# A recommendation tower on one core: how many steps the mixing and the pair products follow a group's gather

## The chip, the cores and the metric

The kernel runs on one core of one Trainium2 chip (trn2), as one launch. The metric is the device time of the program in microseconds (us). Times given for a span are counted from the first to the last instruction that the profile shows.

## The reference, cut to what matters

For each of 512 samples, 26 rows of 64 numbers are taken from 26 embedding tables. They go through a projection and a layer norm, are mixed over the 26 features into 32 rows of 128, normed again, and multiplied pairwise; the lower triangle of the products goes through one more layer with a norm, and then through three dense layers.

```python
e = jnp.stack([tbl_0[ids[:, 0]], ..., tbl_25[ids[:, 25]]], axis=1)     # 512 x 26 x 64
x = layer_norm(dense_t @ Wd.T, gd, bd)
y = layer_norm(jnp.einsum('bnd,ed->bne', sparse_t, Ws), gs, bs)        # sparse_t is e
y = jnp.einsum('bne,pn->bep', y, Wsi)
y = layer_norm(y, gsi, bsi)
y = jnp.swapaxes(y, 1, 2)
T = jnp.concatenate([x[:, None, :], y], axis=1)                        # 512 x 33 x 128
Z = jnp.einsum('bnd,bmd->bnm', T, T)
Zflat = Z[:, TRIL_I, TRIL_J]
out = layer_norm(Zflat @ Wl.T, gl, bl)                                 # 384 of 512 columns are used
...
h = jnp.concatenate([z, r_dense_t], axis=1)
h = jnp.maximum(h @ W_top1 + b_top1, 0.0)
h = jnp.maximum(h @ W_top2 + b_top2, 0.0)
y = h @ W_top3
```

## The kernel before

Everything is fp32. The batch is cut into 4 rounds of 128 samples. A round has 26 tiles of 128 gathered rows, and its tiles come in 8 groups of 4, 4, 2, 4, 4, 2, 4 and 2 tiles (`STARTS`). GpSimd (POOL) issues one indirect DMA for each tile, in this order, 104 in all; a group of round t has to wait only for the transposes of the same group one round earlier.

Each engine runs its own program, written out by hand as a list of steps. Step (t, q) belongs to group q of round t: 32 steps, and then more steps that only finish what is left. Rounds 0 and 1 are unrolled, rounds 2 and 3 are one loop body run twice, and what follows is unrolled again. Engines meet only in semaphores, and each works through its list in order. What a step does for a group that was gathered some steps ago is set by lags. In the kernel before:

- TensorE (PE) in step q: `project` of group q-1 (L375, out of `emb_t`, into `ps_u`); `mix_features` of bank q-3 (L386, 8 short matmuls issued for the 16 samples of a bank, into `ps_y`); `turn_gathers` of group q (L367, transposes, into `ps_u`); `pairs` of bank q-5 (L399, 16 samples, into `ps_z`).
- ScalarE (ACT) in step q: squares of group q-1 (L618) and their root (L626); `copy_gathers` of group q (L611, `emb_t` out of `ps_u`); `root_y` of bank q-4 (L637); `square_y` of bank q-3 (L632).
- VectorE (DVE) in step q: `shift_y` of bank q-3 (L864); `invert_u` of group q-1 (L851); `invert_y` of bank q-4 (L875); `scale_u` of group q-1 (L857, writes `u_norm`, which the mixing reads); `scale_y` of bank q-4 (L881, writes `rows`, which the pair products read); `sum_y` of bank q-3 (L871).

`ps_u`, `ps_y`, `emb_t` and `y` have two buffers each. So `turn_gathers` of group q waits for `scale_u` of group q-2, which frees its half of `ps_u`. On DVE, `scale_u` stands behind `invert_y`, whose root ACT takes only after `copy_gathers` of the same step.

When a round's 8 banks of pairs are done, the rest of the round follows at steps counted from the round's start, all of it relative to `COPY_Z`: `copy_z` on ACT (L652) and `turn_z` on DVE (L889 to L909: a transpose of the pair products and their packing into `z_pack`); one step later `turn_pairs` (L413, transposes of `z_pack`) on PE; at two and three steps `interaction_layer` (L421, 5 chunks: 0 and 1, then 2, then 3, then 4); then `stats_l` and `scale_l` on DVE (L913 to L922); at four steps `turn_layer` (L428) on PE; at five and six `top1` (L439), at seven `top2` (L449). In a step of DVE, `turn_z` stands first. In a step of PE the order is: `project`, `interaction_layer` chunk 3, `mix_features`, `turn_pairs` chunks 0 to 3, `interaction_layer` chunks 0 and 1, then chunk 4, `turn_gathers`, `pairs`, and then the last chunk of `turn_pairs`, chunk 2 of the layer, `turn_layer`, `top1`, `top2`. `turn_z` of round t is due at q = 5 of round t+1, `turn_pairs` at q = 6, the layer at q = 7 and q = 0, `turn_layer` at q = 1, `top1` at q = 2 and 3, `top2` at q = 4.

For the last two rounds the top layers are written apart (`late_top1`, L467, `late_top2`, L483) into banks that the gathers no longer use; in the kernel before, the first of them stands behind `pairs` in the second step after the last gather group, and waits for the last `scale_u`.

Of the kernel before, what the change touches and what calls it, by code (L numbers as in the profile page):

```python
# [35 lines left out]
TOPK = (USED + DD) // 128  # L36


W_LAG = 3
Z_LAG = 5  # L40

COPY_Z = Z_LAG + GROUPS
TURN_Z = COPY_Z + 1
# [39 lines left out]
def dlrm_tower(nc, tbl, ids, base, ident, vecs, bs_row, ws_t, wsi_rows, places, slots, dense_t, wd_t, wl_chunks, picks, w1, w2, out):  # L83
# [4 lines left out]
    with ctx:  # L88
# [111 lines left out]
        def live(t):  # L200

            return not isinstance(t[0], int) or 0 <= t[0] + t[1] < ROUNDS
# [33 lines left out]
        def at(t, q, lag):  # L236

            return (t[0], t[1] + (q - lag) // GROUPS), (q - lag) % GROUPS
# [70 lines left out]
        def _(pe):  # L309
# [69 lines left out]
            def mix_features(t, m):  # L379

                pe.wait_ge(u_scaled, count(GROUPS, t, m + 1))
                wait(pe, y_shifted, count(BANKS, t, m - 1))
                parts = bank_parts(m)
                flat = ps_y[m % 2][:, :, :].rearrange("p b r -> p (b r)")
                for n, (tile, tt, lo, hi, b0, b1) in enumerate(parts):
                    mm = nc.tensor.matmul(flat[:, lo:hi], u_norm[:, tile, :], wsi[:, tt, b0:b1, :],  # L386
                                          start=(n == 0), stop=(n == len(parts) - 1), skip_group_check=True)
                mm.then_inc(y_mm, 1)

            def pairs(t, m):  # L390

                pe.wait_ge(y_scaled, count(BANKS, t, m + 1))
                if m == 0:
                    pe.wait_ge(x_placed, count(1, t, 1))
                    wait(pe, z_copied, count(1, t, 0))
                for b in range(BANK_B * m, BANK_B * (m + 1)):
                    quarter, bb = b % QUARTERS, b // QUARTERS
                    bank, cols = z_cols(bb)
                    mm = nc.tensor.matmul(ps_z[32 * quarter:32 * quarter + 32, bank, cols], rows[:, b, 2:P + 2],  # L399
                                          rows[:, b, 0:P + 1], start=True, stop=True)  # L400
                mm.then_inc(z_mm, 1)
# [14 lines left out]
            def interaction_layer(t, chunks):  # L416
                if chunks[0] == 0:
                    pe.wait_ge(zt_copied, count(2, t, 2))
                    pe.wait_ge(wl_scaled, CHUNKS)
                for c in chunks:  # L420
                    mm = nc.tensor.matmul(ps_p[:, :], z_t[:, c, :], wl[:, c, :], start=(c == 0), stop=(c == CHUNKS - 1))  # L421
                if chunks[-1] == CHUNKS - 1:
                    mm.then_inc(l_mm, 1)
# [30 lines left out]
            def late_top1(late, ks, chunks=range(H1 // 128)):  # L454

                r = LATE[late]
                if ks[0] == DENSE_K[0]:
                    pe.wait_ge(u_scaled, GROUPS * ROUNDS)
                    if chunks[-1] >= 2:
                        pe.wait_ge(y_shifted, BANKS * ROUNDS)  # L460
                    wait(pe, late_h1_ready, 4 * late)
                if ks[-1] == LAYER_K[-1]:
                    pe.wait_ge(lt_ready, r + 1)
                for c in chunks:
                    for k in ks:
                        kd = k - USED // 128
                        mm = nc.tensor.matmul(late_bank(c), w_top1[:, k, 128 * c:128 * (c + 1)],  # L467
                                              l_t[:, k, :] if kd < 0 else dense[:, kd, BT * r:BT * (r + 1)],
                                              start=(k == DENSE_K[0]), stop=(k == LAYER_K[-1]))
                    if ks[-1] == LAYER_K[-1]:  # L470
                        mm.then_inc(late_h1_mm, 1)
# [33 lines left out]
            def step(t, q):  # L505
                if (r := at(t, q, 1)) and live(r[0]):
                    project(*r)
                if r := due(t, q, LAYER[1]):
                    interaction_layer(r, (3,))
                if (r := at(t, q, W_LAG)) and live(r[0]):  # L510
                    mix_features(*r)
# [13 lines left out]
                if after(t, q, COPY_Z - 2):  # L525
                    late_top1(0, LAYER_K, (1,))
                if (r := at(t, q, Z_LAG)) and live(r[0]):
                    pairs(*r)
# [52 lines left out]
        def _(act):  # L581
# [25 lines left out]
            def copy_gathers(t, q):  # L607
                n = len(group_tiles(q)) // 2
                act.wait_ge(emb_turned, count(GROUPS, t, q + 1))
                wait(act, u_mm, count(GROUPS, t, q - 1))  # L610
                nc.scalar.copy(emb_t[:, q % 2, 0:n, :], ps_u[q % 2][:, 0:n, :]).then_inc(emb_copied, 1)  # L611
# [99 lines left out]
            def step(t, q):  # L711
                if r := due(t, q, COPY_Z):
                    copy_z(r)
                if r := due(t, q, LAYER[0]):
                    copy_pairs(r, 1)
                if live(t) and q == Z_LAG:
                    place_x(t)
# [7 lines left out]
                if live(t):  # L725
                    copy_gathers(t, q)
                if (r := at(t, q, W_LAG + 1)) and live(r[0]):
                    root_y(*r)
                if r := due(t, q, LAYER[1]):
                    root_l(r)  # L730
                if in_rounds(t) and (r := due(t, q, TOP2_OUT)):
                    relu2(r)
                if (r := at(t, q, W_LAG)) and live(r[0]):
                    square_y(*r)
# [28 lines left out]
        def _(dve):  # L763
# [161 lines left out]
            def step(t, q):  # L925
                tl, ql = at(t, q, 1)
                tm, qm = at(t, q, W_LAG)
                ty, qy = at(t, q, W_LAG + 1)
                if r := due(t, q, COPY_Z):
# [147 lines left out]
```

## Time and profile before

| | us |
|---|---|
| median of 3 runs | 181.47 |
| lowest, highest | 180.69, 181.93 |
| the profiled execution, its own time | 181.12 |
| its span | 179.3 |

| engine | busy us | share of the span |
|---|---|---|
| PE, matmuls | 153.0 | 85% |
| PE, weight loads (beside the matmuls) | 120.1 | 67% |
| DVE | 119.3 | 67% |
| ACT | 98.2 | 55% |
| POOL | 101.5 | 57% |

The profiled execution took 181.12 us, of which the span from the first to the last instruction is 179.3, so 1.8 us lie around it. Shares of busy time are averages over parts of the program that have different limits; the rows further down are therefore read by stretch. A row of the timeline gives the start of one or several like instructions in us from the span's start, the time from that start to the end of the last of them, the engine and the line of the code, what is written and read, how many there are, and, in brackets, how long the engine had sat idle and for what. One matmul in fp32 shows as two instructions.

### The profile page before, as it was taken

To read this page: it belongs to the slowest core of one execution; us is meant where nothing else is said; L and a number is where in the kernel's file an instruction comes from. 1 tells how busy PE (TensorE), PEld (TensorE's weight loads), DVE (VectorE), ACT (ScalarE), POOL (GpSimd) and SP (SyncE) were. 2 spreads that over 40 slices of the span, in tenths; PEclk is the share of its full clock that TensorE was granted. 3 is DMA by queue.
4 is the path that set the end of the run, shared out by engine and by line. 5 is a ranking of instruction groups with operands and counts; after the bars stand their busy time and mean duration, and the time that the engine had idled before them with its cause. 6 is when DMAs were issued, how large, how long until landed. Compare 5 with 4: busy or idle time off the path is not lost.

```text
span 179.3 us, 4896 instructions
## 1 busy us (share of the span) xinstructions
PE 153.0 (85%) x1784; PEld 120.1 (67%) x1784; DVE 119.3 (67%) x302; ACT 98.2 (55%) x413; POOL 101.5 (57%) x108
## 2 busy tenths in 40 slices
PE   0289868699996597999999899999998997869894
PEld 0276754357875485669999666799986676765683
DVE  3916846388996499669757984987499669660300
ACT  3005635557864577549658774694787535523152
POOL 1777777777777777777777777777774000000000
PEclk9999789999999879999999999999999999999999
DMA  3631826441111111111111111111101000000000
GB/s 96 189 88 29 276 69 188 161 146 26 31 26 29 23 33 28 23 32 25 26 29 27 29 27 28 22 29 22 29 22 22 0 4 2 4 0 0 0 4 0
DMA packets 5295, 8.27 MB, mean 46 GB/s; under 512 B 2400, under 2 KB 3100, under 8 KB 5021
## 3 DMA queue, kind: packets, MB, share of 16 engines
q0 software_dynamic: 3328, 3.41, 8.4%
q1 hardware_dynamic: 1949, 4.62, 7.9%
q8 instruction: 11, 0.18, 0.4%
q14 instruction: 7, 0.06, 0.2%
HBM read 8.03 MB, written 0.00 MB: 45 GB/s over the span
## 4 chain that ended last, share of the span: by engine, by line
PE 38%; POOL 23%; DVE 15%; issue 13%; ACT 7%; DMA 3%; SPq 0%; DVEq 0%; ACTq 0%
POOL emb L304 23%; PE ps_p L421 10%; PE ps_y L386 7%; PE ps_p L439 5%; PE ps_u L375 5%; DVE z L889 5%; ACT u_sq L618 2%; PE ps_z L399 2%; DVE rows L881 2%; DVE y L864 2%; PE ps_z L483 2%; DVE y_var L871 1%; DMA emb<-tbl,idx 1%; PE ps_u L367 1%; DMA idx_base<-base 1%
## 5 line engine op out<-in xcount | busy, mean ns | idle before, releaser
L304 POOL DMA_INDIRECT emb<-tbl,idx x104 | 101.3, 974 | 35.0 <-issue 29.6
L386 PEld LDWEIGHTS ps_y<-wsi,u_norm 128*128 128x128 f32 x256 | 42.1, 198 | 3.1 <-issue 1.4
L386 PE MATMUL ps_y<-wsi,u_norm 128*128 128x192 f32 (+4 forms) x256 | 42.0, 309 | 0.0
L618 ACT ACTIVATE u_sq<-ps_u 128x128 f32<-128x128 f32 x104 | 27.4, 279 | 16.5 <-PE ps_u L375 16.2
L864 DVE SCALAR_TENSOR_TENSOR y<-ps_y,vec,shift 128x512 f32<-128x512 f32 x32 | 23.9, 747 | 18.0 <-PE ps_y L386 18.0
L375 PE MATMUL ps_u<-ws_diag,emb_t 128*128 128x256 f32 x104 | 32.1, 424 | 2.1 <-ACT emb_t L611 1.3
L611 ACT COPY emb_t<-ps_u 128x256 f32<-128x256 f32 (+1 forms) x32 | 10.4, 324 | 28.1 <-PE ps_u L367 28.0
L375 PEld LDWEIGHTS ps_u<-ws_diag,emb_t 128*128 128x128 f32 x104 | 18.4, 200 | 10.9 <-issue 4.6
L632 ACT ACTIVATE y_sq<-y 128x512 f32<-128x512 f32 x32 | 20.0, 624 | 7.4 <-DVE y L864 7.2
L871 DVE TENSOR_REDUCE y_var<-y_sq 128x16 f32<-128x512 f32 x32 | 21.7, 679 | 1.1 <-ACT y_sq L632 1.1
L881 DVE TENSOR_TENSOR rows<-y,y_rstd 128x512 f32<-128x512 f32 x32 | 21.8, 680 | 0.1
L618 ACT ACTIVATION_READ_ACCUMULATOR u_sq<-ps_u 128x1 f32 x104 | 21.7, 209 | 0.0
L421 PE MATMUL ps_p<-wl,z_t 128*128 128x512 f32 x40 | 20.0, 609 | 0.4 <-ACT z_t L664 0.4
L367 PE MATMUL ps_u<-identity,emb 128*128 128x128 f32 x52 | 11.9, 293 | 9.3 <-DMA emb<-tbl,idx 7.3
L857 DVE TENSOR_TENSOR u_norm<-ps_u,u_rstd 128x512 f32<-128x512 f32 (+1 forms) x32 | 17.5, 545 | 0.1
L399 PEld LDWEIGHTS ps_z<-rows 128*32 128x32 f32 x1024 | 11.3, 112 | 8.3 <-issue 5.5
L399 PE MATMUL ps_z<-rows 128*32 128x33 f32 x1024 | 14.9, 200 | 1.3 <-DVE rows L881 1.0
L367 PEld LDWEIGHTS ps_u<-identity,emb 128*128 128x128 f32 x52 | 6.6, 151 | 13.6 <-DMA emb<-tbl,idx 11.8
L875 DVE RECIPROCAL y_rstd<-y_std 128x16 f32<-128x16 f32 x32 | 7.8, 243 | 11.9 <-ACT y_std L637 11.8
L637 ACT ACTIVATE y_std<-y_var,eps 128x16 f32<-128x16 f32 x32 | 9.9, 309 | 1.6 <-DVE y_var L871 1.6
L317 PE MATMUL ps_p<-wd,dense 128*128 128x128 f32 x16 | 4.0, 428 | 7.8 <-DMA dense<-dense_t 7.8
L626 ACT ACTIVATE u_std<-u_var,eps 128x4 f32<-128x4 f32 (+1 forms) x32 | 9.5, 297 | 1.2
(93 smaller groups left out, 165.1 us busy)
## 6 DMA issues: line engine op xcount, KB each, us to landing
emb<-tbl,idx POOLq DMA_INDIRECT x104, 2.4
wl<-wl_chunks SPq DMA_DIRECT2D x1, 1280.0 KB, 5.9
w_top<-w SPq DMA_DIRECT2D x1, 1280.0 KB, 6.3
dense<-dense_t SPq DMA_DIRECT2D x1, 512.0 KB, 3.6
w_top<-w SPq DMA_DIRECT2D x1, 512.0 KB, 4.4
pick<-picks SPq DMA_DIRECT2D x1, 255.0 KB, 2.7
wsi_raw<-wsi_rows SPq DMA_DIRECT2D x1, 208.0 KB, 2.5
wd<-wd_t SPq DMA_DIRECT2D x1, 128.0 KB, 2.5
```

What stands on the lines that cost most here:

```text
L304: pool.indirect_dma_start(emb[:, k, :], None, tbl, bass.IndirectOffsetOnAxis(ap=idx[:, g:g + 1], axis=0),).then_inc(gathered[q], 16)
L367: mm = nc.tensor.transpose(ps_u[q % 2][:, i, :], emb[:, k:k + 2, :].rearrange("p k d -> p (k d)"), identity[:, :])
L375: mm = nc.tensor.matmul(ps_u[q % 2][:, 2 * i:2 * i + 2, :], emb_t[:, q % 2, i, :], ws_diag[:, :, :], start=True, stop=True)
L386: mm = nc.tensor.matmul(flat[:, lo:hi], u_norm[:, tile, :], wsi[:, tt, b0:b1, :], start=(n == 0), stop=(n == len(parts) - 1), skip_group_c ...
L399: mm = nc.tensor.matmul(ps_z[32 * quarter:32 * quarter + 32, bank, cols], rows[:, b, 2:P + 2], rows[:, b, 0:P + 1], start=True, stop=True)
L421: mm = nc.tensor.matmul(ps_p[:, :], z_t[:, c, :], wl[:, c, :], start=(c == 0), stop=(c == CHUNKS - 1))
L618: a = nc.scalar.activation(u_sq[:, q % 2, k, :], ps_u[q % 2][:, k, :], ACT.Square, accum_out=u_var[:, q % 2, k:k + 1])
L632: nc.scalar.activation(y_sq[:, m % 2, :, :], y[:, m % 2, :, :], ACT.Square).then_inc(y_squared, 1)
L857: nc.vector.tensor_tensor(u_norm[:, k:k + n, :], ps_u[q % 2][:, 0:n, :], u_rstd[:, q % 2, 0:n].unsqueeze(2).broadcast_to([128, n, E]), ALU ...
L864: nc.vector.scalar_tensor_tensor(y[:, m % 2, :, :], ps_y[m % 2][:, :, :], col("gs"), shift[:, :].unsqueeze(1).broadcast_to([128, BANK_B, P ...
L871: nc.vector.tensor_reduce(y_var[:, m % 2, :], y_sq[:, m % 2, :, :], AX.X, ALU.add).then_inc(y_summed, 1)
L881: nc.vector.tensor_tensor(rows[:, b0:b0 + BANK_B, 2:P + 2], y[:, m % 2, :, :], y_rstd[:, m % 2, :].unsqueeze(2).broadcast_to([128, BANK_B, ...
```

## The change

Two constants change. `W_LAG`, the steps from a group's gather to its mixing, goes from 3 to 2; `Z_LAG`, the steps to the pair products, from 5 to 4.

```diff
-W_LAG = 3
-Z_LAG = 5
+W_LAG = 2
+Z_LAG = 4
```

`shift_y`, `square_y` and `sum_y` are written with `W_LAG`, and `root_y`, `invert_y` and `scale_y` with `W_LAG + 1`, so all of them move one step nearer to the gather. `COPY_Z = Z_LAG + GROUPS` goes from 13 to 12, and with it everything that is counted from it: `turn_z` is now due at q = 4, `turn_pairs` at q = 5, the layer at q = 6 and 7, `turn_layer` at q = 0, `top1` at q = 1 and 2, `top2` at q = 3. `project`, `turn_gathers`, `copy_gathers`, the squares and `scale_u` stay where they were. No instruction is added or taken away, and POOL's and SyncE's lists are the same.

PE, in the loop body, around the transposes of `z_pack` (L413). L375 is `project`, L386 the mixing, L367 the transposes of the gathers, L399 the pair products; the number behind `ps_u` and `ps_y` is the buffer. Before, this is step q = 6:

```order
L375 MATMUL ps_u1<-ws_diag,emb_t 128x256
L386 MATMUL ps_y1<-wsi,u_norm 128x64
L386 MATMUL ps_y1<-wsi,u_norm 128x192 x2
L386 MATMUL ps_y1<-wsi,u_norm 128x160
L413 MATMUL ps_p<-identity,z_pack 128x128 x4
L367 MATMUL ps_u0<-identity,emb 128x128 x2
L399 MATMUL ps_z<-rows 32x33 x16
```

Now it is step q = 5:

```order
L375 MATMUL ps_u0<-ws_diag,emb_t 128x256 x2
L386 MATMUL ps_y1<-wsi,u_norm 128x64
L386 MATMUL ps_y1<-wsi,u_norm 128x192 x2
L386 MATMUL ps_y1<-wsi,u_norm 128x160
L413 MATMUL ps_p<-identity,z_pack 128x128 x4
L367 MATMUL ps_u1<-identity,emb 128x128
L399 MATMUL ps_z<-rows 32x33 x16
```

The mixed bank is the same one (bank 3), and the transposes of `z_pack` stand behind it as before, but the `project` ahead of it is that of group 4 instead of group 5, and the transposes behind are those of group 5 instead of group 6.

PE, at the end of the loop body and of the last round, from the transposes of group 7 (L367) on. L421 is the interaction layer. Before:

```order
L367 MATMUL ps_u1<-identity,emb 128x128
L399 MATMUL ps_z<-rows 32x33 x16
L421 MATMUL ps_p<-wl,z_t 128x512
L251 REGISTER_ALU
L251 COMPARE_AND_BRANCH
L375 MATMUL ps_u1<-ws_diag,emb_t 128x256
L421 MATMUL ps_p<-wl,z_t 128x512
L386 MATMUL ps_y1<-wsi,u_norm 128x128
L386 MATMUL ps_y1<-wsi,u_norm 128x192 x2
L386 MATMUL ps_y1<-wsi,u_norm 128x96
L421 MATMUL ps_p<-wl,z_t 128x512
L399 MATMUL ps_z<-rows 32x33 x16
```

Now:

```order
L421 MATMUL ps_p<-wl,z_t 128x512
L367 MATMUL ps_u1<-identity,emb 128x128
L399 MATMUL ps_z<-rows 32x33 x16
L251 REGISTER_ALU
L251 COMPARE_AND_BRANCH
L375 MATMUL ps_u1<-ws_diag,emb_t 128x256
L386 MATMUL ps_y0<-wsi,u_norm 128x96
L386 MATMUL ps_y0<-wsi,u_norm 128x192 x2
L386 MATMUL ps_y0<-wsi,u_norm 128x128
L399 MATMUL ps_z<-rows 32x33 x16
```

The chunks of the layer that stood between the transposes of group 7 and the next mixing have moved ahead of those transposes; the mixing behind them is now that of bank 6 instead of bank 5.

## Rows read from the trace of the kernel before

**Rows 1.** The page, part 2: TensorE's granted clock in 40 slices, tenths.

```profile
PEclk9999789999999879999999999999999999999999
```

**Rows 2.** Line L304, POOL's gathers: shortest, median, longest in ns; first and last start.

```profile
L304 POOL DMA_INDIRECT emb<-tbl,idx x104: 940/944/1427, 4.0 to 135.8; - x104
```

**Rows 3.** Timeline, PE: transposes of groups 3 and 4 of round 1.

```profile
56.05 0.44 PE L367 MATMUL ps_u<-identity,emb 128*128 128x128 f32 x2 [1.44 <-DMA emb<-tbl,idx]
...
61.08 0.44 PE L367 MATMUL ps_u<-identity,emb 128*128 128x128 f32 x2 [1.92 <-DMA emb<-tbl,idx]
```

**Rows 4.** Busy time of each engine in stretches; the first row names the columns.

```profile
core 0: us, PE busy (x) PEld busy (x) DVE busy (x) ACT busy (x) POOL busy (x), PEclk, DMA share, GB/s
...
61.00:65.00 4.00, 3.92 (x43) 3.33 (x44) 2.84 (x5) 3.42 (x15) 2.99 (x4) 0.57 0.12 25
...
79.12:112.77 33.65, 32.62 (x434) 27.11 (x433) 26.12 (x61) 23.05 (x101) 25.72 (x27) 1.00 0.12 27
```

**Rows 5.** Timeline of step q = 1 of round 2 and the start of the next.

```profile
82.10 0.38 PE L367 MATMUL ps_u<-identity,emb 128*128 128x128 f32 x2
...
82.84 0.31 ACT L637 ACTIVATE y_std<-y_var,eps 128x16 f32<-128x16 f32 x1
...
83.19 1.03 PE L375 MATMUL ps_u<-ws_diag,emb_t 128*128 128x256 f32 x4
...
83.60 0.69 DVE L857 TENSOR_TENSOR u_norm<-ps_u,u_rstd 128x512 f32<-128x512 f32 x1
...
84.05 1.31 PE L386 MATMUL ps_y<-wsi,u_norm 128*128 128x64 f32 x8
```

**Rows 6.** Timeline, round 2, steps 4 to 6, around `turn_z` (L889).

```profile
94.62 0.38 PE L367 MATMUL ps_u<-identity,emb 128*128 128x128 f32 x2
...
95.33 2.05 PE L449 MATMUL ps_p<-h,w_top 128*128 128x128 f32 x16
...
97.80 2.05 DVE L889 STREAM_TRANSPOSE z<-z_raw 128x1024 f32<-128x1024 f32 x1
...
101.64 0.60 PE L413 MATMUL ps_p<-identity,z_pack 128*128 128x128 f32 x4
...
101.98 0.66 DVE L857 TENSOR_TENSOR u_norm<-ps_u,u_rstd 128x512 f32<-128x512 f32 x1
...
102.80 0.41 PE L367 MATMUL ps_u<-identity,emb 128*128 128x128 f32 x2 [0.56 <-DVE u_norm L857]
...
104.64 0.39 DVE L857 TENSOR_TENSOR u_norm<-ps_u,u_rstd 128x256 f32<-128x256 f32 x1
```

**Rows 7.** Chain of work that ended last, three pieces of round 2: start, us, what.

```profile
106.36 1.77 PE ps_p L421 x4
108.24 0.39 PE ps_z L399 x32
...
110.98 1.07 PE ps_y L386 x8
```

**Rows 8.** Timeline, from group 7 of round 2 to group 0 of round 3.

```profile
107.97 0.27 PE L367 MATMUL ps_u<-identity,emb 128*128 128x128 f32 x1
...
112.77 0.38 PE L367 MATMUL ps_u<-identity,emb 128*128 128x128 f32 x2
...
114.04 0.36 DVE L857 TENSOR_TENSOR u_norm<-ps_u,u_rstd 128x256 f32<-128x256 f32 x1
...
115.70 0.68 DVE L922 TENSOR_SCALAR l_norm<-ps_p,mean_var,l_rstd 128x384 f32<-128x384 f32 x1
```

**Rows 9.** Timeline of the end: last transposes, last shift, last turning of z.

```profile
141.61 0.27 PE L367 MATMUL ps_u<-identity,emb 128*128 128x128 f32 x1
...
148.99 1.16 PE L467 MATMUL ps_u<-dense,w_top 128*128 128x128 f32 x8
...
151.98 0.74 DVE L864 SCALAR_TENSOR_TENSOR y<-ps_y,vec,shift 128x512 f32<-128x512 f32 x1
...
157.34 2.04 DVE L889 STREAM_TRANSPOSE z<-z_raw 128x1024 f32<-128x1024 f32 x1 [1.79 <-ACT z_raw L652]
```

## The prediction

> **What bounds the kernel now.** Ask first whether the gathers or TensorE set the pace. POOL's line of gathers shows starts from 4.0 to 135.8 us [rows 2]: 103 distances, 1.28 us each, so 33.3 us for a round's 26. The timeline of PE shows it waiting for a gather up to round 1: 1.44 us before the transposes of group 3, 1.92 us before those of group 4, at 61.08 us [rows 3]. From there on no such wait ends a matmul's idle time, and the stretches say why: from group 0 of round 2 to group 0 of round 3 are 33.65 us, of which PE is busy for 32.62 [rows 4]. So there are three parts: up to 61.08 us the gathers lead; then PE's list leads, with hardly a microsecond of slack in a round; and behind the last transposes of gathers (141.61 us) a chain through DVE, ACT and PE leads, which reaches the last turning of z at 157.34 [rows 9]. The 22.0 us behind it are untouched by the change (same instructions, same order).
>
> The part to read closely is how late `scale_u` is, because the mixing of a bank now reads a `u_norm` that is one step younger. In step 1 of round 2, `turn_gathers` starts at 82.10, `root_y` at 82.84, `scale_u` runs from 83.60 to 84.29, and PE takes up the next mixing at 84.05 [rows 5]. That mixing reads an older group, so nothing waits today. `scale_u` of four tiles thus ends 2.19 us behind the start of the transposes, and a light step of PE reaches the mixing after 1.95.
>
> **The change part by part.** *Instructions.* None is added or removed, so busy time stays.
>
> *What is gained at the front.* Up to 61.08 us PE waits for gathers. It gets there with one mixing (1.07 us) and one bank of pairs (0.39 us) [rows 7] more behind it, 1.46 us of work taken out of the stretch that it leads. That gathers still set 61.08 is fairly safe: the two waits ahead of it add up to 3.36 us [rows 3], more than the moved work. Upper bound of this gain: 1.5 us.
>
> *What is lost around the turning of z.* In today's round 2, `turn_gathers` of q = 4 starts at 94.62, directly behind a mixing; DVE begins `turn_z` 3.18 us later, at 97.80, and is done with it, `shift_y` and `scale_u` at 102.64, 4.84 us after its start [rows 6]. The first on PE that needs this `scale_u` is `turn_gathers` of q = 6, which idles 0.56 us for it, though the mixing and the first transposes of `z_pack` stand in front as cover [rows 6]. After the change all of this happens a step earlier, at q = 3 to 5, and the first that needs the `scale_u` behind `turn_z` is the mixing itself, in front of those transposes. Counted from the end of mixing 1 in step 3, PE passes 0.3 (transposes), 0.4 (pairs), 1.9 (`top2`, 2.05 less the overlap [rows 6]), 0.87 (`project`, 83.19 to 84.05 [rows 5]), 1.1 (mixing 2), 0.3, 0.4 and 0.87 again: 6.2 us. `scale_u` is done after about 3.0 + 4.84 = 7.8, and PE starts 0.1 later (102.64 to 102.80 today). The wait is 1.6 us. Then the chain is short of time once more, since ACT copies `z_t` ahead of `emb_t` and `root_y`: today `scale_u` starts 1.84 us behind the transposes that follow those of `z_pack` (102.80 to 104.64) [rows 6]. Those now start 0.45 us behind the mixing, and are shorter by a tenth; with four tiles `scale_u` ends 0.45 + 1.74 + 0.66, about 2.8 us behind it. PE, with the transposes of `z_pack`, two-tile transposes and `project` and pairs, is there after 2.0 or 2.1: 0.7 us, and some 0.2 more before the last chunk of `turn_pairs`, which waits for the copy of `z_t`.
>
> *What is lost at the end of a round.* Today two chunks of the layer (0.88 us each, 1.77 for two [rows 7]) stand between `turn_gathers` 7 and the next mixing, one ahead of each. Now none does. From the start of `turn_gathers` 7 PE needs 1.1 us to the mixing of bank 6 (two-tile transposes, pairs, two-tile `project`). `scale_u` of group 6 stands on DVE behind `stats_l`, which starts when chunk 4 is done. In step 0, where `stats_l` stands today, `scale_u` starts 1.27 us behind the transposes (112.77 to 114.04) [rows 8]; with its four tiles, 0.66 us [rows 6], it ends after 1.9. The wait is 0.9 us. `scale_l` ends 3.61 us behind chunk 4 today (115.70 + 0.68 - 112.77) [rows 8], with four tiles 3.9; PE comes to `turn_layer` after 3.8: 0.3 us; behind `scale_l`, `shift_y` and `scale_u` 7 come 0.1 us late.
>
> In a whole round that makes 1.6 + 0.2 + 0.7 + 0.9 + 0.3 + 0.1 = 3.8 us of waits. They replace today's, which are 33.65 - 32.62 = 1.03 us of idle time, or some 1.3 where the modelled end of a matmul covers the start of a wait [rows 4]. Loss per round: 2.5 us, new length about 36.1. The bounds: 1.0 if only the wait around z comes (1.6 - 0.56), 3.8 if today's waits stay beside the new ones. I take 2.5, since each term follows one measured chain. At 36.1 us a round, POOL (33.3) runs ahead and never bounds.
>
> *The sum.* (a) Round 1 from 61.08 to `turn_gathers` 0 of round 2. `turn_z` now falls into PE's waits for gathers and is hidden; the waits behind it (0.7 and 0.2) and at the round's end (0.9) are not, and today's waits of 1.0 to 1.3 go: +0.6 us. The moved mixing is in this: both orders do four mixings and four banks of pairs there. (b) Round 2: +2.5. (c) Round 3 up to `turn_gathers` 7: today 141.61 - 112.77 = 28.84. Three chunks of the layer, 2.64 us, now stand ahead of it, and 1.5 us of added waits (all but the one at the round's end): +4.1. (d) From `turn_gathers` 7 to the last `turn_z`: today 15.73 us [rows 9]. Now, counted from those transposes: mixing 6 runs from 2.0 to 3.1, `scale_l` ends at 4.0, `shift_y` 6 at 4.8, the last `scale_u` at 5.3; `late_top1`, which waits for it and stands ahead of mixing 7, takes 1.0 (its 1.16 less the overlap) [rows 9], `turn_layer`'s three transposes 0.45, mixing 7 1.2: 8.1. `shift_y` 7 starts at 8.2, and from there to `turn_z` are today's 157.34 - 151.98 = 5.36 [rows 9]: 13.6, so -2.1. This is the step that the change saves at the end, and it is worth less than it looks, since the last `scale_u` still stands ahead of the last mixing.
>
> +0.6 + 2.5 + 4.1 - 2.1 = +5.1 us. The profiled execution took 181.12 us in all, 0.35 under the median; 181.1 + 5.1 = 186.2.
>
> **A rule on the clock.** The granted clock fell to its lower level (1.2 instead of 2.4 GHz) in part of 61 to 65 us, a mean of 0.57 [rows 4], right behind the wait of 1.92 us [rows 3]; the page's row of the clock shows two such dips [rows 1] and none in rounds 2 and 3. The Trainium skill, "TensorE: Matmul & The Clock Gate", Part 1: The HAM clock gate, says that the clock is held back by default and that activity releases it; by that, waits added to TensorE could bring further dips. That the one dip here follows a wait agrees.
>
> **The rivals.**
> - *The clock dips again* behind the 1.6 us wait in rounds 2 and 3. 4 us at 0.57 do 2.3 us of work, so a dip costs 1.7 us [rows 4]; two more make 186.2 + 3.4 = 189.6. Against it: the new wait is shorter than the 1.92 us one, and PE is busy ahead of it, where before 61.08 it had already idled 1.44 us a step earlier [rows 3]. Chance 0.10.
> - *Only the wait around z is real*, and ACT and DVE, which idle for 10.6 and 7.5 us of a round [rows 4], run the other chains faster once PE is late. Then (a) is 0, (b) and the waits in (c) 1.0 each, (c) 3.6, (d) -2.5: 181.1 + 2.1 = 183.2; with the wait around z half as long, 182.2. Chance 0.17, about half of it within 1%.
> - *Faster: the saving at the front and the end wins.* One mechanism: `scale_u` is ready at every mixing, as it is today with 0.2 us missing in a light step [rows 5]. Then the 1.46 us done before 61.08 come off in full: 179.6, and down to 179.0 with (d). It decides at `turn_gathers` 7: `scale_u` 6 would have to end within 1.1 us instead of 1.9, and around z within 6.3 instead of 7.8. For it speaks only that the loop's other steps have `top1` as cover. Chance 0.08.
> - The forecast: 0.65.
>
> **How the numbers follow.** About 1% is what a measurement of this kernel can tell from no change, so the limits are 179.7 and 183.3. Faster by more: 0.07 (most of the third rival). Within 1%: 0.12 (the rest of it, half of the second, a little of the forecast's lower end). Slower: 0.81. The forecast's terms are uncertain by some 0.3 us for each of six waits, twice over, which gives 184 to 188. The range takes in most of the second rival and the lower part of the first: 183.0 to 188.4.
>
> **What would show it.** Right: `turn_gathers` 4 of round 1 still at about 61.1 us behind a wait for the gather; PE idle for `u_norm` before L386 1.6 us once and 0.7 to 0.9 us twice in a round; round 2 about 36 us long; the last `turn_z` about 13.6 us behind the last transposes of gathers. The waits of `turn_gathers` for `u_norm` vanish. Wrong: if L386 hardly waits, if rounds stay under 34.5 us, or if the clock's row has dips in rounds 2 and 3.

## The result, and the profile after

| | kernel before | kernel after |
|---|---|---|
| median of the runs | 181.66 us (180.69 to 181.93, 4 runs) | 184.84 us (184.49 to 185.57, 4 runs) |
| the profiled execution, its span | 181.12 us, 179.3 us | 184.49 us, 182.5 us |
| PE idle for `u_norm` before L386 | 0.0 us | 5.8 us in 11 waits |

The ratio of after to before is 1.018, 95% interval 1.016 to 1.021: the change makes the kernel slower, by 3.2 us of the medians. 186.2 us was forecast, 1.4 us more than it took. Medians and ranges hold all runs, while the ratios, here and below, leave out those more than 1.5% above the fastest run of their kernel.

The page of the kernel after: the granted clock in the 40 slices, and the two groups of the mixing (weight loads and matmuls) with the idle time ahead of them.

```profile
PEclk9999999999999999999999999999999999999999
...
L386 PEld LDWEIGHTS ps_y<-wsi,u_norm 128*128 128x128 f32 x256 | 39.8, 192 | 13.3 <-DVE u_norm L857 8.4
L386 PE MATMUL ps_y<-wsi,u_norm 128*128 128x192 f32 (+4 forms) x256 | 42.1, 308 | 5.8 <-DVE u_norm L857 5.8
```

The mixing now waits for `scale_u`, as forecast. The clock's row, against [rows 1], shows no dip in this execution.

The stretches of the kernel after, one from `turn_gathers` 0 of round 2 to that of round 3, one from there to `turn_gathers` 7, and one from there to the last `turn_z`.

```profile
core 0: us, PE busy (x) PEld busy (x) DVE busy (x) ACT busy (x) POOL busy (x), PEclk, DMA share, GB/s
...
79.59:115.12 35.53, 33.26 (x436) 26.87 (x435) 26.20 (x61) 22.90 (x101) 26.99 (x29) 1.00 0.12 27
115.12:147.52 32.40, 30.70 (x392) 25.02 (x391) 23.21 (x52) 20.81 (x92) 16.55 (x18) 1.00 0.08 18
147.52:160.58 13.06, 10.02 (x215) 8.43 (x214) 9.17 (x23) 7.03 (x23) 0.00 (x0) 1.00 0.01 3
```

Against 33.65 us [rows 4] the round has grown by 1.88. Against 28.84 the next stretch has grown by 3.56, and the end has shrunk from 15.73 to 13.06 [rows 8, 9].

Round 2 of the kernel after in the timeline (start, duration): steps 3 to 5, PE and DVE, then from `turn_gathers` 7 on. Mixing 3 is the mixing of bank 3, and so on; it is due in step 5, the one behind `turn_z`.

```profile
92.32 0.38 PE L367 MATMUL ps_u<-identity,emb 128*128 128x128 f32 x2
...
95.20 2.04 DVE L889 STREAM_TRANSPOSE z<-z_raw 128x1024 f32<-128x1024 f32 x1
...
97.77 1.13 PE L375 MATMUL ps_u<-ws_diag,emb_t 128*128 128x256 f32 x4
...
98.34 0.75 DVE L864 SCALAR_TENSOR_TENSOR y<-ps_y,vec,shift 128x512 f32<-128x512 f32 x1
...
99.23 0.67 DVE L857 TENSOR_TENSOR u_norm<-ps_u,u_rstd 128x512 f32<-128x512 f32 x1
...
99.96 1.41 PE L386 MATMUL ps_y<-wsi,u_norm 128*128 128x64 f32 x8 [1.06 <-DVE u_norm L857]
...
102.48 0.33 PE L413 MATMUL ps_p<-identity,z_pack 128*128 128x128 f32 x1 [0.18 <-ACT z_t L662]
102.65 0.70 PE L375 MATMUL ps_u<-ws_diag,emb_t 128*128 128x256 f32 x2
103.69 1.36 PE L386 MATMUL ps_y<-wsi,u_norm 128*128 128x160 f32 x8 [0.34 <-DVE u_norm L857]
...
111.99 0.27 PE L367 MATMUL ps_u<-identity,emb 128*128 128x128 f32 x1
...
112.79 0.69 PE L375 MATMUL ps_u<-ws_diag,emb_t 128*128 128x256 f32 x2
113.92 1.36 PE L386 MATMUL ps_y<-wsi,u_norm 128*128 128x96 f32 x8 [0.44 <-DVE u_norm L857]
...
115.82 0.55 PE L428 MATMUL ps_p<-identity,l_norm 128*128 128x128 f32 x3
```

The idle time in brackets is short of the real wait, since the modelled end of the `project` ahead covers the start of it. Count from the start of `project`: four tiles of it take 0.87 us to the next mixing [rows 5], so mixing 3 could start at 98.64 and starts at 99.96, a wait of 1.32. Two tiles take about half, 0.43: mixing 4 waits 0.61 (103.08 to 103.69), mixing 6 waits 0.70 (113.22 to 113.92). The last chunk of `turn_pairs` waits 0.18, and mixing 7, in step 1, starts 0.97 us behind its four-tile `project` (80.68 to 81.65), which is 0.10 more than 0.87. These are 2.91 us in a round. `turn_layer` at 115.82 does not wait.

The end of the kernel after, from the last `turn_gathers` on.

```profile
147.52 0.27 PE L367 MATMUL ps_u<-identity,emb 128*128 128x128 f32 x1
...
149.38 1.36 PE L386 MATMUL ps_y<-wsi,u_norm 128*128 128x96 f32 x8 [0.53 <-DVE u_norm L857]
...
152.54 1.16 PE L467 MATMUL ps_u<-dense,w_top 128*128 128x128 f32 x8 [1.41 <-DVE u_norm L857]
...
153.86 1.31 PE L386 MATMUL ps_y<-wsi,u_norm 128*128 128x64 f32 x8
...
155.21 0.75 DVE L864 SCALAR_TENSOR_TENSOR y<-ps_y,vec,shift 128x512 f32<-128x512 f32 x1 [1.53 <-PE ps_y L386]
...
160.58 2.04 DVE L889 STREAM_TRANSPOSE z<-z_raw 128x1024 f32<-128x1024 f32 x1 [1.79 <-ACT z_raw L652]
```

`late_top1` (L467) waits 1.41 us for the last `scale_u`, with the last mixing queued behind it. The mixing is released by the same `scale_u`, and comes only at 153.86.

### The profile page after: what moved, and what is told of

Its sections match the earlier page's. It is cut to its first block, busy times and chain, and to the rows that moved or that the text cites. A ratio compares the mean times of both kernels' runs of the same rounds, so it can differ in the third digit from the quotient of the medians.

```text
span 182.5 us, 4892 instructions
## 1 busy us (share of the span) xinstructions
PE 153.2 (84%) x1784; PEld 117.6 (64%) x1784; DVE 119.4 (65%) x302; ACT 97.9 (54%) x413; POOL 101.4 (56%) x108
## 4 chain that ended last, share of the span: by engine, by line
PE 40%; POOL 21%; DVE 16%; issue 13%; ACT 5%; DMA 3%; DVEq 0%; SPq 0%; ACTq 0%
POOL emb L304 21%; PE ps_y L386 11%; PE ps_p L421 10%; PE ps_p L439 5%; DVE z L889 4%; DVE u_norm L857 3%; PE ps_u L375 3%; PE ps_z L399 2%; DVE y_var L871 2%; DVE stats L913 2%; PE ps_z L483 1%; PE ps_u L467 1%; DMA emb<-tbl,idx 1%; DMA idx_base<-base 1%; PE ps_u L367 1%
## 5 line engine op out<-in xcount | busy, mean ns | idle before, releaser
L304 POOL DMA_INDIRECT emb<-tbl,idx x104 | 101.2, 974 | 35.2 <-issue 31.4
L386 PEld LDWEIGHTS ps_y<-wsi,u_norm 128*128 128x128 f32 x256 | 39.8, 192 | 13.3 <-DVE u_norm L857 8.4
L386 PE MATMUL ps_y<-wsi,u_norm 128*128 128x192 f32 (+4 forms) x256 | 42.1, 308 | 5.8 <-DVE u_norm L857 5.8
L375 PE MATMUL ps_u<-ws_diag,emb_t 128*128 128x256 f32 x104 | 31.7, 421 | 1.2 <-ACT emb_t L611 0.5
L375 PEld LDWEIGHTS ps_u<-ws_diag,emb_t 128*128 128x128 f32 x104 | 18.4, 200 | 9.7 <-issue 4.9
L881 DVE TENSOR_TENSOR rows<-y,y_rstd 128x512 f32<-128x512 f32 x32 | 21.9, 685 | 0.1
L871 DVE TENSOR_REDUCE y_var<-y_sq 128x16 f32<-128x512 f32 x32 | 21.7, 678 | 0.0
L421 PE MATMUL ps_p<-wl,z_t 128*128 128x512 f32 x40 | 20.0, 609 | 0.4 <-ACT z_t L664 0.4
L367 PE MATMUL ps_u<-identity,emb 128*128 128x128 f32 x52 | 11.8, 292 | 6.4 <-DMA emb<-tbl,idx 6.3
L399 PEld LDWEIGHTS ps_z<-rows 128*32 128x32 f32 x1024 | 11.1, 111 | 6.9 <-issue 4.8
L399 PE MATMUL ps_z<-rows 128*32 128x33 f32 x1024 | 14.7, 198 | 1.0 <-DVE rows L881 1.0
L367 PEld LDWEIGHTS ps_u<-identity,emb 128*128 128x128 f32 x52 | 7.0, 153 | 10.6 <-DMA emb<-tbl,idx 8.3
```

What stands on the lines that cost most here:

```text
L304: pool.indirect_dma_start(emb[:, k, :], None, tbl, bass.IndirectOffsetOnAxis(ap=idx[:, g:g + 1], axis=0),).then_inc(gathered[q], 16)
L367: mm = nc.tensor.transpose(ps_u[q % 2][:, i, :], emb[:, k:k + 2, :].rearrange("p k d -> p (k d)"), identity[:, :])
L375: mm = nc.tensor.matmul(ps_u[q % 2][:, 2 * i:2 * i + 2, :], emb_t[:, q % 2, i, :], ws_diag[:, :, :], start=True, stop=True)
L871: nc.vector.tensor_reduce(y_var[:, m % 2, :], y_sq[:, m % 2, :, :], AX.X, ALU.add).then_inc(y_summed, 1)
L881: nc.vector.tensor_tensor(rows[:, b0:b0 + BANK_B, 2:P + 2], y[:, m % 2, :, :], y_rstd[:, m % 2, :].unsqueeze(2).broadcast_to([128, BANK_B, ...
```

## The experiments

Theory A is the prediction's: PE's list waits for `scale_u`, above all behind `turn_z`, and the rest is shorter waits of the same kind. Theory B: much of the difference is the variation of the front and the clock from one execution to the next. Theory C: the loss comes with the earlier `turn_z`, layer and retrieval, and not with the mixing. All profiles were cut at the same four marks. "T4" is `turn_gathers` 4 of round 1, "T0" and "T0'" are `turn_gathers` 0 of rounds 2 and 3, "T7" is `turn_gathers` 7 of round 3, "z" the last `turn_z`. From z to the end every one of them takes 21.9 to 22.0 us. All in us:

| kernel (one profiled execution each) | T4 at | T4 to T0 | T0 to T0' | T0' to T7 | T7 to z |
|---|---|---|---|---|---|
| before | 61.08 | 18.04 | 33.65 | 28.84 | 15.73 |
| after | 61.97 | 17.62 | 35.53 | 32.40 | 13.06 |
| after, again | 60.95 | 18.46 | 35.60 | 32.48 | 13.07 |
| mixing alone | 61.63 | 20.49 | 35.25 | 30.28 | 15.00 |
| after, `scale_u` first | 61.86 | 17.15 | 35.61 | 32.99 | 13.33 |
| before, `scale_u` first | 61.81 | 17.59 | 34.08 | 29.27 | 16.00 |
| after, `turn_z` split | 61.82 | 17.17 | 34.44 | 31.29 | 13.06 |
| after, late `late_top1` | 60.95 | 17.61 | 35.53 | 32.39 | 11.84 |
| after, all three | 61.16 | 16.65 | 35.00 | 31.94 | 12.04 |
| before, all three | 63.02 | 17.58 | 33.93 | 29.13 | 15.92 |
| after, split and late | 61.81 | 18.61 | 34.42 | 31.29 | 11.84 |
| before, split and late | 61.54 | 18.02 | 33.65 | 28.87 | 15.73 |
| before, split | 61.65 | 17.75 | 33.84 | 28.88 | 15.73 |

The first two columns differ between executions of one kernel by 1 us (after and after, again), the last three by 0.1. So the verdicts on mechanisms go by the last three, and those on time by medians of many runs.

**The kernel after again**, nothing edited.

> The changed kernel once more, unaltered, to see which parts of its profile repeat. Theory A (late scale_u): the waits of the mixing for u_norm, the round of 35.5 us and the 13.1 us from the last transposes of gathers to the last turn_z repeat within 0.1 us; the 0.9 us by which group 4 of round 1 was turned later (61.97 against 61.08) and the missing dips of the clock belong to the single execution and may differ. Theory B (the gathers came later because of the change): group 4 of round 1 is again turned near 62.0 us. Time 184.5 to 185.5 either way.

184.53 us, ratio 1.014 (1.007 to 1.020). The round is 35.60 us against 35.53, so theory B falls for the rounds. `turn_gathers` 4 of round 1 comes at 60.95 us this time: the 0.9 us by which it was late in the first profile belong to that execution, not to the change.

**The mixing alone.**

```
-W_LAG = 3
+W_LAG = 2
 Z_LAG = 5
```

> W_LAG = 2, but Z_LAG = 5 as before: only the mixing and the norm behind it move. Theory A: the loss sits in the mixing's wait for scale_u, so it is here too: the mixing of bank 4 waits some 1.5 us behind turn_z, a round is 35 to 36 us, and the end saves about 2 us; 183.5 to 185. Theory C (the loss comes with turn_z and the layer, which have moved a step nearer): without that move the kernel is within 1 us of the one before, 181 to 182.5.

187.28 us, ratio 1.030 (1.023 to 1.038): worse than the whole change, so theory C falls. Theory A has the sign and the round (35.25 us, 35 to 36 expected), but not the size: the end saves 0.7 us and not 2 (15.00 against 15.73). The wait of mixing 4 in rounds 1 and 3:

```profile
69.60 1.36 PE L386 MATMUL ps_y<-wsi,u_norm 128*128 128x160 f32 x8 [2.65 <-DVE u_norm L857]
...
138.55 0.70 PE L375 MATMUL ps_u<-ws_diag,emb_t 128*128 128x256 f32 x2
...
139.50 0.75 DVE L864 SCALAR_TENSOR_TENSOR y<-ps_y,vec,shift 128x512 f32<-128x512 f32 x1
140.39 0.67 DVE L857 TENSOR_TENSOR u_norm<-ps_u,u_rstd 128x512 f32<-128x512 f32 x1
...
141.12 1.36 PE L386 MATMUL ps_y<-wsi,u_norm 128*128 128x160 f32 x8 [1.87 <-DVE u_norm L857]
```

With the pairs at five steps, `turn_z` falls into step 5 and it is mixing 4, in step 6, that needs the `scale_u` behind it. The `project` ahead of it has two tiles there (0.70 us long instead of 1.13), so PE asks sooner. The idle time is 1.87 us against 1.06, 2.04 in round 2 and 2.65 in round 1. The `project` explains 0.4 us of the difference; the rest stays open. But the short waits of the whole change are missing in rounds 2 and 3, and the three stretches from T0 on add up to 80.53 us, no more than the 80.99 of the kernel after. What makes this kernel slower lies in round 1: T4 to T0 is 20.49 us, against 17.62 and 18.46. There the earlier `turn_z` of the whole change starts at 59.70 us, while PE waits for the gather of `turn_gathers` 4 (61.97); at five steps it starts at 64.63, behind that wait, and PE waits for it in full. The second number of the change thus repairs a part of what the first one costs.

**The pairs alone.**

```
 W_LAG = 3
-Z_LAG = 5
+Z_LAG = 4
```

> The kernel before with only the second number changed: the mixing stays three steps behind the gather, the pair products come four steps behind instead of five, and with them the turning of z, the layer and the retrieval. The mixing then still reads a `u_norm` from a step before, so theory A expects none of the waits at L386 for it (idle time there under 0.3 us in all); but the pairs now read a `y` that is one step younger, so waits of the pairs (L399) for `rows` may come in its place. The end is untouched or better by at most 1 us, since the mixing of the last bank, which leads there, has not moved. Time 181 to 183 us. The rival, that the loss came from the retrieval and the layer being moved, says 184 us or more.

262.21 us (257.84 to 263.38): both theories missed by some 80 us. The waits of PE in this kernel (total, count, longest), and one of them in the timeline:

```profile
PE ps_z L399 <- DVE rows L881: 65.0, 32, 2.7
```

```profile
102.48 0.38 PE L367 MATMUL ps_u<-identity,emb 128*128 128x128 f32 x2
...
102.90 0.37 ACT L611 COPY emb_t<-ps_u 128x256 f32<-128x256 f32 x1 [3.47 <-PE ps_u L367]
103.17 0.31 ACT L637 ACTIVATE y_std<-y_var,eps 128x16 f32<-128x16 f32 x1
...
103.96 0.68 DVE L881 TENSOR_TENSOR rows<-y,y_rstd 128x512 f32<-128x512 f32 x1
...
104.69 0.46 PE L399 MATMUL ps_z<-rows 128*32 128x33 f32 x32 [1.83 <-DVE rows L881]
```

The pairs read `rows`, which a bank gets in the DVE step after its mixing, behind `root_y`, and `root_y` stands on ACT behind `copy_gathers` of the same step, which waits for PE's `turn_gathers`. With pairs one step behind the mixing, each of the 32 banks waits from the transposes just ahead of it on PE through the copy, `root_y` and `scale_y`: 102.48 to 104.69 us here, and 65.0 / 32 = 2.0 us of idle time in the mean. The mixing waits nowhere for `u_norm`. So the two numbers can't be tried singly without paying for it: with the orders of the engines as they are, the pairs need two steps behind the mixing, and the change keeps these two (5 - 3 before, 4 - 2 after). In this kernel the mean granted clock is 0.86, which adds to the time beside the 65.0 us.

**`scale_u` ahead of `stats_l` and `invert_y`**, in the kernel after (and, as a control, the same in the kernel before).

```
     invert_u(tl, ql)
+    scale_u(tl, ql)
     stats_l(r)
     invert_y(ty, qy)
-    scale_u(tl, ql)
```

> The changed kernel with scale_u moved ahead of stats_l and invert_y on VectorE, directly behind invert_u; turn_z stays first. Theory A: the waits of mixings 4 and 6 (0.34 and 0.44 us of idle time, 0.6 and 0.7 later starts) go, the one behind turn_z stays at 1.0 to 1.3 us; a round comes down from 35.5 to 34.2 to 34.5, and the kernel to 180 to 181.5, faster than the kernel before. Theories B and C: the order of small instructions on VectorE, which idles for 7 us in a round, changes less than 0.5 us: 184.5 to 185.3.

> The control: the same reordering in the kernel before, where only turn_gathers waits for scale_u. Theory A: almost nothing, at most the wait of 0.56 us around turn_z shrinks by 0.2; 181.0 to 181.8. If it gains as much as in the changed kernel, the reordering helps for a reason that has nothing to do with the mixing's lag.

After: 185.05 us, ratio 1.012 (1.002 to 1.022), a miss: no gain over the kernel after. Before: 182.46 us, ratio 1.003 (0.999 to 1.007), above its range too; in its profile each of the last three stretches is 0.3 to 0.4 us longer than without the edit. The waits at mixings 4 and 6 went, as said, and came back elsewhere. The timeline of the edited kernel after, at the end of round 1:

```profile
77.54 0.69 DVE L913 BATCH_NORM_STATS2 stats<-ps_p 128x6 f32<-128x512 f32 x1
...
79.01 0.38 PE L367 MATMUL ps_u<-identity,emb 128*128 128x128 f32 x2
...
80.12 0.68 DVE L922 TENSOR_SCALAR l_norm<-ps_p,mean_var,l_rstd 128x384 f32<-128x384 f32 x1
...
80.86 0.55 PE L428 MATMUL ps_p<-identity,l_norm 128*128 128x128 f32 x3 [1.03 <-DVE l_norm L922]
```

`turn_layer` now waits 1.03 us for `l_norm`, and the idle time of mixing 3 in round 2 has gone from 1.06 to 1.31. What DVE does is not less, so what is moved back becomes the next thing that PE asks for. This is the 0.3 us wait of the prediction, not there in the kernel after, and real as soon as `stats_l` is 0.7 us later.

**`turn_z` split**, in the kernel after: its two transposes stay in front, its five packing copies run behind `scale_u`.

```
     nc.vector.transpose(z_sums[:, 0:P], z_raw[:, :, 0]).then_inc(z_ready, 1)
+
+def pack_z(t):
     wait(dve, z_turned, past(2, t, 0))
...
     scale_u(tl, ql)
+    if r := due(t, q, COPY_Z):
+        pack_z(r)
```

> The changed kernel with turn_z cut in two: its two transposes stay first in the step, its five packing copies move behind scale_u, about 1 us of work taken from ahead of scale_u. Theory A: the mixing of bank 3 starts some 0.9 us earlier behind turn_z, a round falls from 35.5 to 34.6 us, and the kernel to 182.2 to 183.2. If the copies are missed at once by turn_pairs (theory D: the chain of z itself is what PE cannot cover), the round stays at 35.5 and the wait stands before L413 instead.

181.69 us, ratio 1.001 (0.997 to 1.004), 0.5 us under theory A's range. Moving copies that take 1.0 us (97.39 to 98.40 in the kernel after) takes the whole loss away: 184.53 - 181.69 = 2.84 us. Its timeline, with mixings 3, 4 and 6, and its round 2:

```profile
97.52 0.68 DVE L857 TENSOR_TENSOR u_norm<-ps_u,u_rstd 128x512 f32<-128x512 f32 x1
...
98.25 1.41 PE L386 MATMUL ps_y<-wsi,u_norm 128*128 128x64 f32 x8
...
102.00 1.36 PE L386 MATMUL ps_y<-wsi,u_norm 128*128 128x160 f32 x8 [0.34 <-DVE u_norm L857]
...
112.23 1.36 PE L386 MATMUL ps_y<-wsi,u_norm 128*128 128x96 f32 x8 [0.44 <-DVE u_norm L857]
```

```profile
78.99:113.43 34.44, 33.23 (x436) 26.85 (x435) 25.93 (x61) 22.88 (x101) 26.21 (x28) 1.00 0.14 27
```

Mixing 3 shows no idle time; counted from its `project` (97.16), as above, a wait of 0.22 us is left of the 1.32. PE's busy time in the round is that of the kernel after (33.23 and 33.26 us), so the 1.09 us between 35.53 and 34.44 are idle time that went, and 1.11 went in the next stretch. Counted from `turn_gathers` 0, every step of PE up to the `project` ahead of mixing 3 starts within 0.01 us of where it does in the kernel after, and from mixing 3 on every step starts 1.09 to 1.11 us earlier: the edit acts at this one wait, and the short waits (0.34 and 0.44 us of idle time, as in the kernel after) stay. From T0 to z the change had cost 80.99 - 78.22 = 2.77 us; 2.20 of these go with the split.

**The first `late_top1` behind the last mixing**, in the kernel after.

```
 if after(t, q, COPY_Z - 3):
+    late_top1(0, DENSE_K, (0, 1))
     late_top1(0, LAYER_K, (0,))
...
-if after(t, q, COPY_Z - 4):
-    late_top1(0, DENSE_K, (0, 1))
```

> The changed kernel with the first late_top1 moved behind the last mixing. Theory A: the last turn_z comes 1.2 to 1.4 us earlier (11.7 to 11.9 us behind the last transposes of gathers instead of 13.1), rounds stay at 35.5; 183.0 to 183.6. If the end is bound by something else, 184.3 to 185.

183.27 us, ratio 1.009 (1.006 to 1.013). The rounds do not change, and from T7 to z it is 11.84 us instead of 13.06. In its timeline the last mixing follows `scale_u` at once, and `late_top1` comes behind it.

```profile
146.48 0.27 PE L367 MATMUL ps_u<-identity,emb 128*128 128x128 f32 x1
...
151.49 1.41 PE L386 MATMUL ps_y<-wsi,u_norm 128*128 128x64 f32 x8 [0.64 <-DVE u_norm L856]
152.74 1.05 PE L467 MATMUL ps_u<-dense,w_top 128*128 128x128 f32 x8
```

That is 5.01 us behind the transposes against 6.34 in the kernel after (147.52 to 153.86).

**All three together**: the split, the late `late_top1`, and `scale_u` with the packing behind it ahead of `invert_y` (but behind `stats_l`); in the kernel after and in the kernel before.

> The changed kernel with both of these and with scale_u ahead of invert_y but behind stats_l. Theory A: the waits behind turn_z shrink by 0.9, the one before mixing 4 (0.6) goes, turn_layer does not wait; round 34.0 to 34.3; last turn_z 11.9 us behind the last transposes; 179 to 180.8, faster than the kernel before. If the freed waits come back elsewhere, as they did when scale_u also went ahead of stats_l, 181 to 183.

> The control: the same three edits in the kernel before (lags of 3 and 5). Theory A: there only turn_gathers waits for scale_u, 0.56 us a round, so the rounds gain 0.3 to 0.5 and then meet POOL's pace of 33.3; the last mixing comes 1 us earlier: 179.5 to 181. If it is faster than the changed kernel with the same edits, the shorter lags have no merit even with their waits taken down.

182.22 us, ratio 1.003 (1.001 to 1.005), and 182.35 us, ratio 1.003 (1.000 to 1.006). Theory A missed both; for the first, the other case on record, that the waits come back elsewhere (181 to 183), holds. In the timeline of the first:

```profile
97.35 0.28 DVE L903 COPY z_pack<-z 128x256 f32<-128x256 f32 x1
...
98.39 0.24 DVE L874 RECIPROCAL y_rstd<-y_std 128x16 f32<-128x16 f32 x1
...
101.47 1.36 PE L386 MATMUL ps_y<-wsi,u_norm 128*128 128x160 f32 x8 [0.60 <-DVE u_norm L856]
```

The five copies now stand ahead of `invert_y`, and with it ahead of all that DVE does for the next step. The wait before mixing 4 is 0.60 us of idle time, against 0.34 in the kernel after, and it starts 3.99 us behind mixing 3 (97.48) instead of 3.73. Against the kernel with the split and the late `late_top1` alone (next), counted from `turn_gathers` 0, `turn_layer` starts 0.3 us later (1.00 instead of 0.70), mixing 3 another 0.1, mixing 4 another 0.26, and mixing 6 takes 0.1 back: 0.58 us of the round. In the kernel before, `z_pack` itself came late:

```profile
104.33 0.63 PE L413 MATMUL ps_p<-identity,z_pack 128*128 128x128 f32 x4 [0.86 <-DVE z_pack L910]
```

**The two edits that worked, without the third**: the split and the late `late_top1`, in the kernel after and in the kernel before; and the split alone in the kernel before.

> The kernel after with the two edits that worked alone put together: `turn_z` does only its two transposes in its old place, its packing copies run behind `scale_u`; and the first `late_top1` (DENSE_K, positions 0 and 1) stands behind the last mixing. Each edit touched another stretch, so theory A says that they add: round 2 stays at 34.4 us as with the split alone (against 35.5 of the kernel after), and from the last transposes of gathers to the last `turn_z` it is 11.8 us as with the late `late_top1` alone (against 13.06). Time 181.7 - 1.2 = 180.5 us, 180.1 to 181.0, ratio about 0.994. The rival says that the edits disturb each other at the end (the packing behind `scale_u` makes `y` late there, where nothing covers it): then 181.5 or more.

> The same two edits in the kernel before (three steps of lag for the mixing, five for the pairs). There `late_top1` already stood behind all that waits, with its `scale_u` one step earlier, and the packing copies cost only the 0.56 us wait of `turn_gathers` 6. Theory A: rounds 33.4 to 33.8 us against 33.65, and from `turn_gathers` 7 to the last `turn_z` about 15.8 us as before (15.73): 181.2 to 182.0 us, ratio 0.997 to 1.002. If the lag of before is simply the better one once both have the edits, this comes out under the other kernel; by theory A it comes out 0.5 to 1.2 us above it.

> Only the split of `turn_z` in the kernel before. It takes the packing copies (2.0 us) out from ahead of `scale_u`, so the 0.56 us wait of `turn_gathers` 6 goes; but the copies then run about 1.4 us later, and the transposes of `z_pack` on TensorE, which today have no wait, may get one of up to 0.8 us. Theory A: between a gain of 0.5 and a loss of 0.3 us a round, so 180.9 to 182.3 us. The split gained 2.85 us in the kernel after; if it gained as much here, the loss of the change would not have been the wait behind `turn_z`.

| edits | on two and four steps | on three and five steps |
|---|---|---|
| none | 184.53 us, 1.014 (1.007 to 1.020) | 1 |
| split | 181.69 us, 1.001 (0.997 to 1.004) | 181.63 us, 1.000 (0.998 to 1.001) |
| split and late | 180.66 us, 0.995 (0.993 to 0.998) | 181.73 us, 1.000 (0.998 to 1.002) |
| split, late, `scale_u` ahead of `invert_y` | 182.22 us, 1.003 (1.001 to 1.005) | 182.35 us, 1.003 (1.000 to 1.006) |

All three runs came out as theory A said. The stretches of the kernel with two steps and both edits:

```profile
80.42:114.84 34.42, 33.21 (x436) 26.87 (x435) 25.94 (x61) 22.89 (x101) 26.19 (x28) 1.00 0.15 27
114.84:146.13 31.29, 30.65 (x392) 25.03 (x391) 22.92 (x52) 20.79 (x92) 16.42 (x18) 1.00 0.11 19
146.13:157.97 11.84, 9.97 (x215) 8.39 (x214) 9.18 (x23) 7.12 (x23) 0.00 (x0) 1.00 0.01 3
```

The gains add: 34.42 and 31.29 us are those of the split (34.44, 31.29), 11.84 is that of the late `late_top1`. With both, the shorter lag beats the kernel before by 0.5%, small, though the interval leaves out 1, and the longer lag gains nothing from the same edits. From T0 to z it is 77.55 us against 78.22, 0.67 us less; the medians differ by 1.2 us, and the rest lies in the front, which varies by as much. The split took 0.56 us of wait [rows 6] from the kernel before and put 0.67 us before L413 in its place, as the timeline of the kernel before with the split alone shows:

```profile
103.03 0.63 PE L413 MATMUL ps_p<-identity,z_pack 128*128 128x128 f32 x4 [0.67 <-DVE z_pack L911]
```

The last two lines of the table differ only in where `invert_y` stands: with two and four steps, behind `scale_u` and the copies the round is 35.00 us long, ahead of them 34.42.

## Why the prediction was right, and where it was off

The direction and the mechanism hold: it is slower, and by PE's waits for `scale_u`. The sum was too high by about 1.8 us against the profiled execution (5.1 forecast, 184.49 - 181.12 = 3.37 measured), and 184.84 lies in the lower half of the range. By its steps:

- *The gathers still set 61.08 us*: right. `turn_gathers` 4 of round 1 waits 1.87 us for its gather at 61.97, and 1.88 us at 60.95 in the second profile. The mixing and the pairs taken out of the stretch brought nothing at the front.
- *(a), +0.6 us*: `turn_gathers` 0 of round 2 comes at 79.59 and at 79.41 us in the two profiles, 0.5 and 0.3 later than at 79.12. Right within what this stretch varies, though `turn_z` wasn't hidden in full in the first of them: 0.42 us of idle time are left before mixing 3 of round 1.
- *(b), round 2, +2.5 us*: +1.88. Term by term, forecast and measured: mixing 3 behind `turn_z` 1.6 and 1.32; the last chunk of `turn_pairs` 0.2 and 0.18; mixing 4 0.7 and 0.61; mixing 6 0.9 and 0.70; `turn_layer` 0.3 and none; mixing 7, 0.1 and 0.10. Together 3.8 and 2.9, mis-sized by 0.9. The waits of before, which go, were put at 1.3 and are worth 2.91 - 1.88 = 1.03. The chain behind `turn_z` took 4.70 us from the start of `turn_z` at 95.20 to the end of `scale_u` at 99.90, not 4.84, and started 2.88 us behind the transposes of group 3 (92.32), not 3.0. The mixing started 7.64 us behind them instead of 7.9, and PE was ready for it after 6.32, not 6.2. (The forecast's own terms, 7.9 less 6.2, give 1.7 and not the 1.6 that went into its sum.)
- *That today's waits go*: right. No wait of L367 for `u_norm` is left.
- *(c), round 3 up to the last `turn_gathers`, +4.1 us*: +3.56. The 2.64 us of layer chunks that now stand ahead are in it, and it is short by the same waits as (b).
- *(d), the end, -2.1 us*: -2.67. The wait before mixing 6 and its start were as forecast (1.86 us behind the transposes, 2.0 forecast); the last `scale_u` ends 4.96 us behind them instead of 5.3, and mixing 7 starts at 6.34 instead of 6.8. `late_top1` stands ahead of the last mixing as described, at a price of 1.2 us by the run that moved it; 1.0 was in the sum.
- +0.5 + 1.9 + 3.6 - 2.7 = +3.3 us, against +0.6 + 2.5 + 4.1 - 2.1 = +5.1.

The term that failed most is the sum of the short waits. In a round, 2.2 us were given to all waits but the one behind `turn_z`, and the timeline has 1.59; that one was given 1.6 and took 1.32. It is not that a longer wait ahead makes the short ones cheaper: in the kernel with the split they are as long (0.34 and 0.44 us) without the 1.1 us ahead of them. Two of them, 0.7 and 0.9, were read too long by 0.1 and 0.2, and one of 0.3 did not come at all. Over rounds 2 and 3 and the end, 4.5 us were forecast, 3.2 of them for the wait behind `turn_z`; 2.77 came, and the split takes 2.20 of these away.

The rivals: *only the wait around z is real* (183.2) is false as worded, since the short waits stand in the timeline, but the result, 184.84, lies in the middle between it and the forecast. Its (c) and (d), 3.6 and -2.5, were nearer than the forecast's to the 3.56 and -2.67 measured; its (a) and (b), 0 and 1.0 against 0.5 and 1.9, were too low. *Faster* (179.6): no, for `scale_u` is not ready at mixings 3, 4 and 6; once most of the first of those waits is taken away, the kernel is level with before, and with `late_top1` moved as well it is faster, but by 0.5% and not by the 1% of this rival, and with `scale_u` still late at mixings 4 and 6. *The clock dips again* (189.6): rounds 2 and 3 of the kernel after are at 1.00 throughout, so the waits of 1.3 us brought none. In the kernel with the pairs alone, with 2.0 us of idle time at each of 32 banks, the mean clock is 0.86, but not evenly: 0.73 from 83 to 110 us and 1.00 from 110 to 137, with waits for `rows` in both. The Trainium skill, "TensorE: Matmul & The Clock Gate", Part 1: The HAM clock gate, says that the throttled clock is the default and that activity releases it; the first of these two stretches agrees, and the second shows that such waits do not bring a dip each time.

## What to carry to other kernels

In this kernel a step of lag less was paid for mostly at the one place where a long piece of another engine's work stands ahead of what is now asked for: look for the step with the longest such piece (here `turn_z`, with its copies 3.2 us), not for the mean one, and put behind the urgent operation whatever of the piece no one needs yet. When an operation is moved ahead, ask what it pushes back and who waits for that: `scale_u` ahead of `stats_l` and `invert_y` removed two waits, made one of 1.03 us and lengthened another. Where one lag feeds another, as the mixing feeds the pairs, look at the distance between them before changing one alone: here each change alone was slower than both together.

## What was not expected of the hardware

A few of POOL's gathers are longer than the usual 0.94 us [rows 2], and in the kernel after all six longer ones between 60 and 130 us end 0.22 us behind the end of a reduction `sum_y` (L871) on DVE. Two rows of the timeline for one of them:

```profile
100.21 1.11 POOL L304 DMA_INDIRECT emb<-tbl,idx  x1 [0.30 <-issue]
...
100.42 0.68 DVE L871 TENSOR_REDUCE y_var<-y_sq 128x16 f32<-128x512 f32 x1
```

The gather ends at 101.32, the reduction at 101.10. In the kernel with the split five of the six longer gathers do the same, 0.21 to 0.23 us behind such a reduction, and in the kernel before all five. Why was not tried; POOL has slack here, so it costs nothing.

The packing copy of 128 elements (L903) took 0.22 us in the kernel after and, in rounds 2 and 3 of the kernel before, 0.44, with the same instruction and tile; the other two of the kernel before took 0.22 as well. Why is open. That is a part of why the chain behind `turn_z` was 0.14 us shorter than read.

Where the clock falls to its lower level differs between executions of the same kernel. The first profile of the kernel after shows 9 in every slice; in the second the granted clock is 0.90 from 60 to 62 us, 0.50 (the lower level, 1.2 GHz) from 62 to 64 and 0.75 from 64 to 66, right behind the wait of 1.88 us for the gather. There `turn_gathers` 4 of round 1 comes 1.02 us earlier, but the `project` behind it takes 2.07 us instead of 1.13, and the transposes of `z_pack` come at 65.50 against 65.68: the dip has eaten most of the early start. Both have their last `turn_z` at the same time (160.58 and 160.56 us).
